# One layer of a vision tower: direct rows for the last head's scores, reordered direct rows of the solve's result, and zero products in TensorE's waits

## The chip, the cores and the metric

The kernel runs on one NeuronCore of a Trainium2 chip, in one launch. The metric is the device time of one execution in microseconds (us). The profile comes from one execution of its own; "span" is the time from the first to the last instruction in it.

## The reference

The input is 16 images of 96x96 pixels with 3 channels. What is computed, cut to what matters here:

```python
# h: patches (16x16 pixels) @ W_lin + bias, class token ahead, + position: 16 x 37 x 256
q, k, v = silu(causal_conv4(h @ Wq)), silu(causal_conv4(h @ Wk)), silu(causal_conv4(h @ Wv))
# 8 heads; q, k: 128 wide, v: 64 wide; q and k L2-normalised; gate alpha, beta for each token and head
def step(state, inp):
    retained = einsum('bhvk,bhk->bhv', state, k_t)
    state = a4 * (state - b4 * retained[..., None] * k_t) + b4 * v_t[..., None] * k_t
    return state, einsum('bhvk,bhk->bhv', state, q_t)
out = scan(step, 0, ...)                      # over the 37 tokens of each image
out = out * rsqrt(mean(out * out) + eps) * o_norm_w * silu(h @ Wg)
h = layernorm(h + out @ Wo)
h = layernorm(h + int8_quantized_matmul(h, weight_q) * scale + bias)
```

## The kernel before, in words

There are 16 sequences of 37 tokens, 592 tokens in all, and 8 heads. The work runs in stages, each engine has its instructions in an order written out by hand, and semaphores join them.

**Scores.** For each head `h` TensorE computes keys and queries (`project`, L983), VectorE and ScalarE convolve and squash them, and `scores(h)` (L995) makes for each sequence the products of its keys with its keys and queries: 37 rows of 74 numbers. They lie in PSUM `SC` with the token in the partition; ScalarE's `copy_e(h)` (L514) brings them to SBUF `e_sb[h % 3]`, where each half of the partitions (0 to 36 and 64 to 100, the "parity" `par`) holds 8 sequences side by side.

**The turn.** The solve wants another layout, `X` of 128 partitions: one partition for each pair of a sequence and a head, holding all its 37x74 numbers. So `e_store` (L288) writes each half to DRAM (`e_rows`), and `x_read` (L292) reads the 16 partitions of a head back. For heads 0 to 6 SP issues both stores and, one head later, the read. For head 7 SP issues one store and ScalarE's queue the other, and the read waits for both (`late_e_stored`).

**The solve.** VectorE scales `X` by the decays and then runs 36 steps `solve(s)`, s from 36 down to 1, of two operations each (L792, L795). Each step needs a column `Ls` that ScalarE scales (`scaled_l`, L538); ScalarE makes these in three batches (s 36 to 29, 28 to 20, 19 to 1), with work for TensorE between them. Rows of the result are scaled into `Wout[j]` as they are final: j = 0, 1, 2 by GpSimd (`row_out`, L440), j = 3, 4 by VectorE (`late_row_out`, L802). Piece 3 holds rows 4 to 7, piece 4 rows 0 to 3.

**The turn back.** `Wt` has the token in the partition again. Pieces 0 to 2 go through DRAM (`w_store` L296, `w_read` L300). Pieces 3 and 4 go row by row, from SBUF straight to SBUF, one DMA for each row and parity (`w_row`, L305): 8 on SP's queue for parity 0, 8 on ScalarE's for parity 1. SP's order is store 2, wait, read 2, rows of piece 3, rows of piece 4.

**TensorE meanwhile.** After the scores it computes values and gates (`from_h` L1018), the convolution of the values (`v_convolved` L1029), transposes (L1047), norms (L1037), and puts the residual into PSUM (L1102). Then `keep_busy` (L1106) multiplies a tile of zeros, 128x512 in bf16, into a bank that nobody reads: 29 products in 11 portions that wait for `solve_step`, then 18 more after `wout_made[4]`. These are 47 in all. Only then comes `output(0)` (L1120), which needs the whole of `Wt`.

**The end.** `output(i)` for i = 0 to 7 makes one pair of heads for half of the tokens. ScalarE squares it (`square_o`, L632), VectorE gates it (`gated`, L818), TensorE sums the squares (`square_sums`, L1130), and ScalarE takes logarithm and exponential (L637, L641). VectorE's `normed(i)` (L835) gives what `out_project(i, tiles)` (L1139) multiplies, for five tiles of up to 128 tokens. Then come, in three groups of tiles (0 and 1; 2 and 3; 4), a layer norm (`stats`, L855 and L844 to L846), quantisation, transposes (`q_trans`, L1147; clipped by VectorE, L877), the int8 product (`ffn`, L1153), a second layer norm and the stores.

```python
            for s in range(12, 1, -1):
                pe.wait_ge(solve_step, steps_before(s))
                keep_busy(3 if s > 5 else 2)
            pe.wait_ge(wout_made[NOUT - 1], 1)
            keep_busy(18)
            output(0)
```

Of the kernel before, what the change touches and what calls it, by code (L numbers as in the profile page):

```python
# [15 lines left out]
P = 128  # L16
NSEQ, T = 16, 37
NCP = NSEQ // 2
SEAT = 64
NTOK = NSEQ * T  # L20
HSEQ = NSEQ // 2
HTOK = HSEQ * T
# [5 lines left out]
H, KD, VD = 8, 128, 64  # L28
# [4 lines left out]
XW = 2 * T  # L33
# [12 lines left out]
OUT_ROWS = ((28, T), (18, 28), (8, 18), (4, 8), (0, 4))  # L46
NDRAM = 3
NOUT = len(OUT_ROWS)
# [23 lines left out]
def vit_layer(nc, xT, wlin, wq, wk, wv, wg, wab, wo, pos, vecs, taps, adt, onw, idn, wffn, fvec, out):  # L72
    with ExitStack() as ctx:
# [6 lines left out]
        def sem(name):  # L80
            return ctx.enter_context(nc.semaphore(name))
# [152 lines left out]
        unit_taken = sem("unit_taken")  # L234
        vdiag_made = sem("vdiag_made")
        vconv_done = sem("vconv_done")
        late_e_stored = sem("late_e_stored")
        xv_copied = sem("xv_copied")
        l_scaled = sem("l_scaled")
        v_silu = sem("v_silu")  # L240
# [46 lines left out]
        def e_store(q, h, par):  # L287
            return q.dma_start(e_rows[h, par].rearrange("n s c -> s n c"),  # L288
                               e_sb[h % 3][par * SEAT:par * SEAT + DROWS, :].rearrange("s (n c) -> s n c", c=XW))

        def x_read(q, h):
            return q.dma_start(X[h:P:H, :, :, :].rearrange("p s x t -> p (s x t)"),  # L292
                               e_rows[h].rearrange("x n s c -> (x n) (s c)")[:, 0:T * XW])

        def w_store(q, j, par):
            return q.dma_start(w_rows[j][par].rearrange("s p t -> p s t"), Wout[j][par * SEAT:(par + 1) * SEAT, :, :])  # L296

# [11 lines left out]
        @block.sync  # L309
        def _(sp):  # L310
            for j in range(NF):
                sp.dma_start(x_sb[:, 0, j, :], xT[0, j]).then_inc(patch_loaded[j], 16)
                sp.dma_start(wlin_sb[:, j, :], wlin[j]).then_inc(patch_loaded[j], 16)
            for j in range(NF):
                sp.dma_start(x_sb[:, 1, j, :], xT[1, j]).then_inc(late_patch_loaded[j], 16)
            for p in range(NPAIR):
                sp.dma_start(wkq_sb[:, 0, p, :, :], wk[p]).then_inc(wk_loaded[p], 16)
                sp.dma_start(wkq_sb[:, 1, p, :, :], wq[p]).then_inc(wq_loaded[p], 16)
            sp.dma_start(ident[:, :], idn).then_inc(ident_loaded, 16)
            sp.dma_start(wv_sb[:, :, :, :], wv).then_inc(wv_loaded, 16)  # L320

            sp.wait_ge(z_copied, 1)
            sp.dma_start(z_rows, z_sb[:, :]).then_inc(z_stored, 16)
            sp.wait_ge(z_stored, 16)
            for par in range(2):
                p = slice(par * SEAT, (par + 1) * SEAT)
                for row, z in ((0, za), (BETA_ROW, zb)):
                    sp.dma_start(z[p, :], z_rows[row:row + H, :].rearrange("h (n x t) -> x n h t", x=2, t=T)[par]).then_inc(z_loaded, 16)
            sp.dma_start(wg_sb[:, :, :, :], wg).then_inc(wg_loaded, 16)
            sp.dma_start(wo_sb[:, :, :], wo).then_inc(tail_loaded, 16)  # L330
            sp.dma_start(wf8[:, :], wffn).then_inc(tail_loaded, 16)
            sp.dma_start(fv_sb[:, :, :], fvec.unsqueeze(0).broadcast_to([P, 2, D])).then_inc(tail_loaded, 16)
            sp.dma_start(onw_sb[:, :], onw).then_inc(tail_loaded, 16)

            for h in range(H + 1):
                if h < H:
                    sp.wait_ge(e_copied, h + 1)
                    e_store(sp, h, 0).then_inc(e_stored[h % 2], 16)
                    if h < H - 1:
                        e_store(sp, h, 1).then_inc(e_stored[h % 2], 16)  # L340
                if h > 0:
                    if h < H:
                        sp.wait_ge(e_stored[(h - 1) % 2], 32 * ((h - 1) // 2 + 1))
                    else:
                        sp.wait_ge(e_stored[1], 16 * H - 16)
                        sp.wait_ge(late_e_stored, 16)
                    x_read(sp, h - 1).then_inc(x_loaded, 16)

            for j in range(NDRAM):
                sp.wait_ge(wout_made[j], 1)  # L350
                for par in range(2):
                    w_store(sp, j, par).then_inc(w_stored[j], 16)
                sp.wait_ge(w_stored[j], 32)
                for par in range(2):
                    w_read(sp, j, par).then_inc(w_early, 16)
            for j in range(NDRAM, NOUT):
                sp.wait_ge(wout_made[j], 1)
                for s in range(*OUT_ROWS[j]):
                    w_row(sp, j, 0, s).then_inc(w_last, 16)

            sp.wait_ge(res_made, 2)
            sp.dma_start(out[0:2 * P, :].rearrange("(n p) d -> p n d", p=P), res[:, 0:2, :]).then_inc(stored, 16)
            sp.wait_ge(late_res_made, 2)
            sp.dma_start(out[2 * P:4 * P, :].rearrange("(n p) d -> p n d", p=P), res[:, 2:4, :]).then_inc(stored, 16)
            sp.wait_ge(late_res_made, 3)
            sp.dma_start(out[4 * P:NTOK, :], res[0:TAIL, 4, :]).then_inc(stored, 16)
            sp.wait_ge(stored, 16 * 3)
# [120 lines left out]
        def _(act):  # L488
# [115 lines left out]
            copy_xv(0)  # L604
            copy_e(7)
            act.wait_ge(e_copied, H)
            e_store(act, H - 1, 1).then_inc(late_e_stored, 16)
            copy_xv(1)
            silu_v(0)
            copy_xv(2)  # L610
# [99 lines left out]
        def _(dve):  # L710
# [51 lines left out]
            dve.wait_ge(zeroed, N_ZEROED)  # L762
            dve.tensor_tensor_scan(dec[:, :], alpha[:, :, :].rearrange("p s t -> p (s t)"), diag[:, :], 0.0, ALU.mult, ALU.add).then_inc(decay_scanned, 1)

            dve.wait_ge(x_loaded, 16 * H)
            x_flat = X[:, :, :, :].rearrange("p s x t -> p (s x t)")
            dve.tensor_scalar(n2c[:, :], x_flat[:, 0:T * XW:XW + 1], EPS_NORM2, None, ALU.max).then_inc(solve_pre, 1)
            dve.wait_ge(solve_pre, 1)
# [188 lines left out]
        def _(pe):  # L957
# [146 lines left out]
            def keep_busy(count):  # L1104
                for _ in range(count):
                    pe.matmul(PO[0], warm[:, 0:P], warm[:, :], start=True, stop=True)  # L1106

            def output(i):
                p, half = i % NPAIR, i // NPAIR
                pe.wait_ge(v_copied, NPAIR)  # L1110
                pe.wait_ge(w_early, W_READS)
                pe.wait_ge(w_last, W_DIRECT)
                if i > 0:
                    pe.wait_ge(og_made, 2 * i - 1)
                for n in range(half * NCP // 2, (half + 1) * NCP // 2):
                    for s in range(2):
                        r = slice(s * SEAT, s * SEAT + T)
                        at = (n - half * NCP // 2) * T
                        for h in range(2):
                            mm = pe.matmul(PO[(2 * i + s) % 3][h * VD:(h + 1) * VD, at:at + T], Vt[r, p, n, h * VD:(h + 1) * VD],  # L1120
                                           Wt[r, n, 2 * p + h, :], start=True, stop=True)
                mm.then_inc(o_done, 1)
# [37 lines left out]
            pe.wait_ge(wout_made[NOUT - 1], 1)  # L1160
            keep_busy(18)
            output(0)
            output(1)
            square_sums(0)
            output(2)
# [13 lines left out]
            for i in range(1, NPAIR):  # L1179
                out_project(i, (0, 1))  # L1180
            out_project(4, (2, 3))
            out_project(5, (2, 3))
            out_project(6, (2,))
            out_project(7, (2,))
# [56 lines left out]
```

## Time and profile before

| | us |
|---|---|
| median of 2 timed runs | 164.45 |
| the two runs | 162.72 and 166.18 |
| the profiled execution, its own time | 162.53 |
| its span | 160.7 |
| TensorE busy (share of the span) | 139.8 (87%) |
| VectorE busy | 104.4 (65%) |
| ScalarE busy | 76.2 (47%) |
| mean granted TensorE clock, share of full speed | 0.959 |

How to read the views: a timeline line is start, duration, engine, line of the kernel, operation, output<-inputs, count; the bracket at its end is how long the engine sat idle before it, and what released it. "SPq" and "ACTq" are the issue of DMAs by SP and by ScalarE. In the list of one line's instructions, the three durations are minimum, median and maximum, then the first and last start. "PEld" is TensorE's loading of weights, which overlaps its products. A matmul's duration has the way through the array in it, so the distance from start to start is what a row of them costs.

### The profile page before, as it was taken

What the parts mean: (1) busy time and instruction counts of PE and PEld (TensorE: products, weight loads), DVE (VectorE), ACT (ScalarE), POOL (GpSimd) and SP (SyncE); (2) the same over time, 40 slices, a digit from 0 to 9 for tenths busy, and PEclk for the clock granted to TensorE, in tenths of its full rate; (3) what the DMA queues carried; (4) which work ended last, traced back from release to release, by engine and by line L of the source; (5) the groups of instructions that cost most, each with busy time, mean ns of one, the idle gap of its engine ahead of it and who ended that gap; (6) DMA issues with size and microseconds to landing.
All of it is one profiled execution on the core that took longest, in us unless ns stands there. A gap on an engine that the chain in (4) does not pass through costs nothing.

```text
span 160.7 us, 2855 instructions
## 1 busy us (share of the span) xinstructions
PE 139.8 (87%) x1042; PEld 89.7 (56%) x1043; DVE 104.4 (65%) x232; ACT 76.2 (47%) x157; POOL 58.2 (36%) x76
## 2 busy tenths in 40 slices
PE   7999999999999999799999999979977888792410
PEld 2677746556566566576868865464435546561200
DVE  0120349996897789954979989996004448478693
ACT  2100136466547567613666297530313579745520
POOL 8200100099999999801960010020000000056702
PEclk9999999999999999999999999999999999998555
DMA  4999802720441244551002102121300000000012
GB/s 127 295 265 325 324 28 67 286 57 8 97 102 41 62 106 100 100 104 44 0 0 42 42 4 47 47 39 40 48 11 2 4 0 6 0 0 0 0 65 86
DMA packets 18324, 12.14 MB, mean 76 GB/s; under 512 B 13396, under 2 KB 16548, under 8 KB 18124
## 3 DMA queue, kind: packets, MB, share of 16 engines
q1 hardware_dynamic: 16550, 11.64, 26.5%
q10 hardware_dynamic: 1760, 0.31, 1.1%
q8 instruction: 8, 0.13, 0.3%
q14 instruction: 6, 0.05, 0.1%
HBM read 8.73 MB, written 3.07 MB: 73 GB/s over the span
## 4 chain that ended last, share of the span: by engine, by line
PE 70%; DVE 12%; ACT 11%; issue 3%; POOL 1%; DVEq 0%; ACTq 0%
PE PB L983 20%; PE PB L1029 10%; PE PB L1018 9%; PE PB L969 8%; PE PB L1106 6%; PE SC L995 5%; DVE conv L737 3%; PE PB L1037 3%; PE SC L1047 2%; ACT squares L632 2%; ACT L641 2%; DVE squares L818 2%; PE PB L1102 2%; PE PB L960 1%; ACT squares L641 1%
## 5 line engine op out<-in xcount | busy, mean ns | idle before, releaser
L737 DVE SCALAR_TENSOR_TENSOR conv<-PB,tap_sb,conv 128x576 f32<-128x576 f32 (+2 forms) x48 | 37.7, 799 | 10.0 <-ACT conv L503 8.7
L983 PE MATMUL PB<-hT,wkq_sb 128*128 128x80 f32 (+3 forms) x132 | 36.3, 429 | 0.0
L983 PEld LDWEIGHTS PB<-hT,wkq_sb 128*128 128x128 f32 x132 | 20.7, 190 | 15.8 <-issue 14.8
L503 ACT ACTIVATE conv<-PB,tap_sb 128x592 f32<-128x592 f32 x16 | 12.1, 754 | 26.8 <-PE PB L983 26.8
L460 POOL TENSOR_TENSOR rs<-ve,mhalf_c 128x2 f32<-128x2 f32 (+1 forms) x6 | 4.1, 677 | 40.8 <-DVE ve L846 40.7
L1029 PE MATMUL PB<-xv,vdiag 128*128 128x296 f32 (+3 forms) x64 | 16.1, 404 | 0.0
L792 DVE TENSOR_TENSOR tmp<-X,Ls 128x36 f32<-128x36 f32 (+17 forms) x36 | 14.5, 402 | 2.4 <-ACT Ls L538 1.2
L795 DVE TENSOR_TENSOR X<-X,tmp 128x36 f32<-128x36 f32 (+17 forms) x36 | 15.2, 421 | 1.2
L1029 PEld LDWEIGHTS PB<-xv,vdiag 128*128 128x128 f32 x64 | 11.8, 190 | 2.9
L508 ACT ACTIVATE KQ<-conv 128x592 f32<-128x592 f32 x16 | 11.2, 700 | 3.1 <-DVE conv L737 3.1
L969 PE MATMUL PB<-x_sb,wlin_sb 128*128 128x288 f32 x48 | 12.2, 410 | 0.0
L1139 PE MATMUL PB<-wo_sb,squares 128*128 128x256 f32 (+1 forms) x40 | 9.5, 385 | 1.8 <-DVE squares L835 1.8
L818 DVE TENSOR_TENSOR squares<-PB,gateT 128x148 f32<-128x148 f32 x11 | 3.1, 307 | 12.1 <-ACT squares L632 12.0
L969 PEld LDWEIGHTS PB<-x_sb,wlin_sb 128*128 128x128 f32 x48 | 9.0, 192 | 3.4 <-DMA wlin_sb<-wlin 1.0
L995 PE MATMUL SC<-KQ 128*37 128x74 f32 x256 | 9.8, 229 | 1.2 <-ACT KQ L508 0.8
L1106 PE MATMUL PB<-warm 128*128 128x512 bf16 x46 | 10.1, 379 | 0.1
L430 POOL TENSOR_TENSOR nk<-n2c,half_c 128x37 f32<-128x37 f32 x1 | 6.8, 6837 | 7.9 <-DVE cs L772 7.9
L440 POOL TENSOR_TENSOR Wout<-X,rn 128x81 f32<-128x81 f32 (+2 forms) x3 | 1.9, 630 | 21.3 <-DVE X L795 21.3
L995 PEld LDWEIGHTS SC<-KQ 128*37 128x37 f32 x256 | 8.4, 114 | 2.0 <-ACT KQ L508 1.0
L1139 PEld LDWEIGHTS PB<-wo_sb,squares 128*128 128x128 f32 (+1 forms) x40 | 7.0, 182 | 4.3 <-issue 3.0
L1018 PE MATMUL PB<-hT,wv_sb 128*128 128x512 f32 (+1 forms) x32 | 9.3, 435 | 0.0
L399 POOL TENSOR_SCALAR vdiag<-ident,tap_sb 128x128 f32<-128x128 f32 x16 | 9.3, 620 | 0.0
(117 smaller groups left out, 211.9 us busy)
## 6 DMA issues: line engine op xcount, KB each, us to landing
x_sb<-xT SPq DMA_DIRECT2D x12, 144.0 KB, 3.3
e_rows<-e_sb SPq DMA_DIRECT2D x15, 111.0 KB, 2.9
X<-e_rows SPq DMA_DIRECT2D x8, 171.1 KB, 3.3
wkq_sb<-wk SPq DMA_DIRECT2D x4, 256.0 KB, 5.4
wkq_sb<-wq SPq DMA_DIRECT2D x4, 256.0 KB, 5.6
wlin_sb<-wlin SPq DMA_DIRECT2D x6, 128.0 KB, 3.4
wv_sb<-wv SPq DMA_DIRECT2D x1, 512.0 KB, 5.9
wg_sb<-wg SPq DMA_DIRECT2D x1, 512.0 KB, 3.7
```

Source lines behind the costliest of these rows:

```text
L503: act.activation(conv[c % 3][:, :], bank_of(c), ACT.Copy, scale=tap_sb[:, i:i + 1]).then_inc(conv0_made, 1)
L508: act.activation(KQ[:, c // 2, :, c % 2, :], conv[c % 3][:, :].rearrange("p (n t) -> p n t", t=T), ACT.Silu).then_inc(silu_done, 1)
L737: dve.scalar_tensor_tensor(y[:, :, d:], x[:, :, 0:T - d], tap_sb[:, i:i + 1], y[:, :, d:], ALU.mult, ALU.add).then_inc(tapped, 1)
L792: dve.tensor_tensor(part, X[:, s:s + 1, 1, s:T].broadcast_to([P, s, rows]), Ls[:, s, 0:s].unsqueeze(2).broadcast_to([P, s, rows]), ALU.mul ...
L795: dve.tensor_tensor(X[:, 0:s, 1, s:T], X[:, 0:s, 1, s:T], part, ALU.subtract).then_inc(solve_step, 1)
L969: mm = pe.matmul(PB[m][:, half, 0:HPATCH], wlin_sb[:, j, m * P:(m + 1) * P], x_sb[:, half, j, :], start=(j == 0), stop=(j == NF - 1))
L983: mm = pe.matmul(flat((c + 2) % 3)[:, lo:hi], wkq_sb[:, x, p, k, h * KD:(h + 1) * KD], hT[:, k, lo:hi], start=(k == 0), stop=(k == DC - 1))
L995: mm = pe.matmul(SC[s * SEAT:s * SEAT + T, n // 4, (n % 4) * XW:(n % 4 + 1) * XW], KQ[:, h, 2 * n + s, 0, :], KQ[:, h, 2 * n + s, :, :].re ...
L1018: mm = pe.matmul(flat(u % 3)[:, lo:hi], wt[:, p, k, :], hT[:, k, lo:hi], start=(k == 0), stop=(k == DC - 1))
L1029: mm = pe.matmul(y[:, :, d:], vdiag[:, p * KS + d, :], x[:, :, 0:T - d], start=(d == 0), stop=(d == KS - 1))
L1106: pe.matmul(PO[0], warm[:, 0:P], warm[:, :], start=True, stop=True)
L1139: mm = pe.matmul(PX[n], OT[:, p, t], wo_sb[:, p, :], start=False, stop=(last and n != 0))
```

## The change

It does three things.

1. Head 7's scores go straight from `e_sb` to `X`, without DRAM: `x_direct` copies one sequence's 37 pieces of 74 numbers into one partition of `X`. There are 16 such DMAs of 37x74 numbers (10.7 KB), 8 of parity 0 on SP's queue and 8 of parity 1 on ScalarE's. SP's read of head 6 stands in the middle of its eight.
2. On SP's queue the four direct rows of piece 3 come ahead of the wait for the stores of piece 2 and of their two reads.
3. `stay_awake(count)` multiplies zeros, 216 columns in bf16, into a part of `SC` that nobody reads: 8 products between `output(0)` and `output(1)`, and 24 ahead of `out_project(5, (2, 3))`. The 47 products of `keep_busy` stay.

```diff
+        def x_direct(q, h, par, n):
+            to = (par * NCP + n) * H + h
+            return q.dma_start(X[to:to + 1, :, :, :].rearrange("p s x t -> p (s x t)"),
+                               e_sb[h % 3][par * SEAT:par * SEAT + T, n * XW:(n + 1) * XW])
...
+            for h in range(H - 1):
+                sp.wait_ge(e_copied, h + 1)
+                for par in range(2):
+                    e_store(sp, h, par).then_inc(e_stored[h % 2], 16)
                 if h > 0:
-                    if h < H:
-                        sp.wait_ge(e_stored[(h - 1) % 2], 32 * ((h - 1) // 2 + 1))
-                    else:
-                        sp.wait_ge(e_stored[1], 16 * H - 16)
-                        sp.wait_ge(late_e_stored, 16)
+                    sp.wait_ge(e_stored[(h - 1) % 2], 32 * ((h - 1) // 2 + 1))
                     x_read(sp, h - 1).then_inc(x_loaded, 16)
+            sp.wait_ge(e_copied, H)
+            for n in range(NCP // 2):
+                x_direct(sp, H - 1, 0, n).then_inc(x_direct_loaded, 16)
+            sp.wait_ge(e_stored[0], 16 * H)
+            x_read(sp, H - 2).then_inc(x_loaded, 16)
+            for n in range(NCP // 2, NCP):
+                x_direct(sp, H - 1, 0, n).then_inc(x_direct_loaded, 16)
...
             for j in range(NDRAM):
                 sp.wait_ge(wout_made[j], 1)
                 for par in range(2):
                     w_store(sp, j, par).then_inc(w_stored[j], 16)
-                sp.wait_ge(w_stored[j], 32)
-                for par in range(2):
-                    w_read(sp, j, par).then_inc(w_early, 16)
-            for j in range(NDRAM, NOUT):
-                sp.wait_ge(wout_made[j], 1)
-                for s in range(*OUT_ROWS[j]):
-                    w_row(sp, j, 0, s).then_inc(w_last, 16)
+                if j < NDRAM - 1:
+                    rows_back(j)
+            rows_direct(NDRAM)
+            rows_back(NDRAM - 1)
+            rows_direct(NDRAM + 1)
...
             copy_e(7)
             act.wait_ge(e_copied, H)
-            e_store(act, H - 1, 1).then_inc(late_e_stored, 16)
+            for n in range(NCP):
+                x_direct(act, H - 1, 1, n).then_inc(x_direct_loaded, 16)
             copy_xv(1)
...
-            dve.wait_ge(x_loaded, 16 * H)
+            dve.wait_ge(x_loaded, 16 * (H - 1))
+            dve.wait_ge(x_direct_loaded, 16 * 2 * NCP)
...
+            def stay_awake(count):
+                for _ in range(count):
+                    pe.matmul(SC[:, 1, HTOK:512], warm[:, 0:P], warm[:, 0:512 - HTOK], start=True, stop=True)
...
             output(0)
+            stay_awake(8)
             output(1)
...
             out_project(4, (2, 3))
+            stay_awake(24)
             out_project(5, (2, 3))
```

`rows_back(j)` holds the wait for `w_stored[j]` and the two `w_read`, `rows_direct(j)` the wait for `wout_made[j]` and its four `w_row`, as they stood before.

SP's queue from the last two reads of scores to the direct rows, in the kernel before (L288 and L292 are the store and the read of scores, L296 and L300 those of result pieces, L305 a direct row):

```order
54 L288 DMA e_rows<-e_sb 48x8x74 [waits e_copied]
55 L292 DMA X<-e_rows 16x2738 [waits e_stored0]
56 L292 DMA X<-e_rows 16x2738 [waits late_e_stored,e_stored1]
```

```order
65 L296 DMA w_rows<-Wout 64x10x37 [waits wout_made2]
66 L296 DMA w_rows<-Wout 64x10x37
67 L300 DMA Wt<-w_rows 10x2368 [waits w_stored2]
68 L300 DMA Wt<-w_rows 10x2368
69 L305 DMA Wt<-Wout 1x64x37 [waits wout_made3]
70 L305 DMA Wt<-Wout 1x64x37 x3
71 L305 DMA Wt<-Wout 1x64x37 [waits wout_made4]
72 L305 DMA Wt<-Wout 1x64x37 x3
```

The same two places of SP's queue in the changed kernel (L297 is the direct copy of scores, L301, L305 and L310 are what L296, L300 and L305 were):

```order
54 L297 DMA X<-e_sb 1x37x74 [waits e_copied]
55 L297 DMA X<-e_sb 1x37x74 x3
56 L292 DMA X<-e_rows 16x2738 [waits e_stored0]
57 L297 DMA X<-e_sb 1x37x74 x4
```

```order
66 L301 DMA w_rows<-Wout 64x10x37 [waits wout_made2]
67 L301 DMA w_rows<-Wout 64x10x37
68 L310 DMA Wt<-Wout 1x64x37 [waits wout_made3]
69 L310 DMA Wt<-Wout 1x64x37 x3
70 L305 DMA Wt<-w_rows 10x2368 [waits w_stored2]
71 L305 DMA Wt<-w_rows 10x2368
72 L310 DMA Wt<-Wout 1x64x37 [waits wout_made4]
73 L310 DMA Wt<-Wout 1x64x37 x3
```

The last store and its read gave way to eight direct copies around the read of head 6, and the four rows of piece 3 moved ahead of the wait for `w_stored2`.

TensorE's queue in the middle of the output projections, before (L1130 sums squares, L1139 is `out_project`, L1147 the transposes behind it):

```order
160 L1130 MATMUL SC<-squares,blk 128x296
161 L1139 MATMUL PB<-wo_sb,squares 128x256 x12
162 L1139 MATMUL PB<-wo_sb,squares 80x256 x2
163 L1139 MATMUL PB<-wo_sb,squares 128x256 x2
164 L1139 MATMUL PB<-wo_sb,squares 80x256 x2
165 L1147 MATMUL PB<-idb,wlin_sb 128x128 x4
```

And in the changed kernel (L1150, L1159 and L1167 are what L1130, L1139 and L1147 were, L1126 is `stay_awake`):

```order
161 L1150 MATMUL SC<-squares,blk 128x296
162 L1159 MATMUL PB<-wo_sb,squares 128x256 x8
163 L1126 MATMUL SC<-warm 128x216 x24
164 L1159 MATMUL PB<-wo_sb,squares 128x256 x4
165 L1159 MATMUL PB<-wo_sb,squares 80x256 x2
166 L1159 MATMUL PB<-wo_sb,squares 128x256 x2
167 L1159 MATMUL PB<-wo_sb,squares 80x256 x2
168 L1167 MATMUL PB<-idb,wlin_sb 128x128 x4
```

The 24 zero products stand behind the eighth of the twelve; every later product is queued behind them.

## Rows read from the trace of the kernel before

**Rows 1.** The chain that ended last, 67 to 120 us: start, duration, engine and line.

```profile
67.40 2.32 PE PB L1018 x8
...
75.71 3.87 PE PB L1029 x16
...
106.48 2.49 PE PB L1102 x20
...
109.03 10.09 PE PB L1106 x46
119.12 0.65 PE PB L1120 x32
```

**Rows 2.** Timeline of VectorE, 62 to 122 us.

```profile
74.65 0.20 DVE L767 TENSOR_SCALAR n2c<-X 128x37 f32<-128x37 f32 x1 [4.15 <-DMA X<-e_rows]
...
83.61 0.42 DVE L792 TENSOR_TENSOR tmp<-X,Ls 128x252 f32<-128x252 f32 x1 [0.60 <-ACT Ls L538]
...
93.40 0.52 DVE L792 TENSOR_TENSOR tmp<-X,Ls 128x342 f32<-128x342 f32 x1 [0.57 <-ACT Ls L538]
...
111.33 0.31 DVE L802 TENSOR_TENSOR Wout<-X,rn 128x148 f32<-128x148 f32 x1
```

**Rows 3.** Line L1106, the zero products of `keep_busy`: durations, first and last start.

```profile
L1106 PEld LDWEIGHTS PB<-warm x47: 98/98/98, 108.7 to 118.5; 128*128 128x128 bf16 x47
L1106 PE MATMUL PB<-warm x46: 379/379/379, 109.0 to 118.7; 128*128 128x512 bf16 x46
```

**Rows 4.** Timeline of SP's DMA issues, 68 to 118 us.

```profile
68.14 0.30 SPq L288 DMA_DIRECT2D e_rows<-e_sb  x1
68.58 3.73 SPq L292 DMA_DIRECT2D X<-e_rows  x2
...
111.17 0.65 SPq L300 DMA_DIRECT2D Wt<-w_rows  x2
111.86 5.37 SPq L305 DMA_DIRECT2D Wt<-Wout  x8
```

**Rows 5.** From issue to landing, the direct rows of line L305.

```profile
DMA to landing us min/median/max: 2.1/2.7/3.8
```

**Rows 6.** Timeline of ScalarE's DMA issues, 62 to 122 us.

```profile
68.14 0.37 ACTq L288 DMA_DIRECT2D e_rows<-e_sb  x1
...
109.10 5.05 ACTq L305 DMA_DIRECT2D Wt<-Wout  x8
```

**Rows 7.** From issue to landing, the reads of scores, line L292.

```profile
DMA to landing us min/median/max: 2.8/3.3/4.4
```

**Rows 8.** Timeline of TensorE, 120 to 154 us.

```profile
120.65 0.25 PE L1120 MATMUL SC<-Wt,wkq_sb 37*64 37x37 f32 x2 [0.93 <-DVE squares L818]
...
135.03 3.62 PE L1139 MATMUL PB<-wo_sb,squares 128*128 128x256 f32 x16
139.47 1.10 PE L1139 MATMUL PB<-wo_sb,squares 128*128 128x256 f32 x4 [0.82 <-DVE squares L835]
140.94 3.69 PE L1139 MATMUL PB<-wo_sb,squares 128*128 128x256 f32 x16 [0.37 <-DVE squares L835]
...
146.13 0.61 PE L1153 MATMUL PB<-wf,wlin_sb 128*128 128x256 bf16 x4 [0.38 <-DVE wlin_sb L877]
...
151.36 1.03 PE L1153 MATMUL PB<-wf,wlin_sb 128*128 128x256 bf16 x4 [0.39 <-DVE wlin_sb L877]
```

**Rows 9.** Timeline of VectorE, 143 to 147 us.

```profile
143.77 0.74 DVE L855 BATCH_NORM_STATS2 st<-PB 128x6 f32<-128x256 f32 x2
...
144.84 0.42 DVE L855 BATCH_NORM_STATS2 st<-PB 80x6 f32<-80x256 f32 x1
...
145.79 0.49 DVE L877 TENSOR_SCALAR wlin_sb<-PB 128x256 bf16<-128x256 bf16 x2
```

**Rows 10.** The page's granted TensorE clock, the span in 40 equal slices, in tenths.

```profile
PEclk9999999999999999999999999999999999998555
```

**Rows 11.** Busy time by stretch; the clock stands behind POOL's column.

```profile
147.60:147.80 0.20, 0.00 (x0) 0.00 (x0) 0.20 (x2) 0.20 (x1) 0.20 (x1) 0.73 0.00 0
```

More of the change, by code:

```diff
@@ L236, in vit_layer @@
         vconv_done = sem("vconv_done")
-        late_e_stored = sem("late_e_stored")
+        x_direct_loaded = sem("x_direct_loaded")
         xv_copied = sem("xv_copied")
@@ L333, in _, with rows_back, rows_direct @@
             sp.dma_start(onw_sb[:, :], onw).then_inc(tail_loaded, 16)
-            for h in range(H + 1):
-                if h < H:
[L337 to L340, printed above, removed]
-                if h > 0:
-                    if h < H:
-                        sp.wait_ge(e_stored[(h - 1) % 2], 32 * ((h - 1) // 2 + 1))
-                    else:
-                        sp.wait_ge(e_stored[1], 16 * H - 16)
-                        sp.wait_ge(late_e_stored, 16)
-                    x_read(sp, h - 1).then_inc(x_loaded, 16)
+            for h in range(H - 1):
+                sp.wait_ge(e_copied, h + 1)
+                for par in range(2):
+                    e_store(sp, h, par).then_inc(e_stored[h % 2], 16)
+                if h > 0:
+                    sp.wait_ge(e_stored[(h - 1) % 2], 32 * ((h - 1) // 2 + 1))
+                    x_read(sp, h - 1).then_inc(x_loaded, 16)
+            sp.wait_ge(e_copied, H)
[5 more added lines that the diff above has]
+                x_direct(sp, H - 1, 0, n).then_inc(x_direct_loaded, 16)
+            def rows_back(j):
+                sp.wait_ge(w_stored[j], 32)
+                for par in range(2):
+                    w_read(sp, j, par).then_inc(w_early, 16)
+            def rows_direct(j):
+                sp.wait_ge(wout_made[j], 1)
+                for s in range(*OUT_ROWS[j]):
+                    w_row(sp, j, 0, s).then_inc(w_last, 16)
             for j in range(NDRAM):
```

## The prediction

> **What bounds the kernel now.** I read three views in this order: the chain that ended last, for the place of each change; the timelines of the two DMA queues and of VectorE, for what each edit can move; and the list of the zero products' starts, for what TensorE does while the DMAs land.
>
> The chain lies on TensorE from 67.40 us, when the scores of head 7 are done, to the residual at 106.48, and on from 109.03 through the zero products of `keep_busy` to `output(0)` at 119.12 [rows 1]. VectorE's solve runs beside it from 74.65 to 111.64 (111.33 and 0.31) [rows 2]. The reader is to see that the solve and its DMAs are beside the chain, not on it. The zero products start from 109.0 to 118.7, and the weight loads, 47 of them, from 108.7 to 118.5: a start every 9.8/46 = 0.213 us, without a hole [rows 3]. So TensorE reaches them late, when most of the waits inside them are long met, and 47 x 0.213 = 10.0 us after 109.03 is 119.0. Whatever the DMAs do, `output(0)` can't start before 118.7 + 0.213 = 118.93, and it starts at 119.05 to 119.12. The last of SP's direct rows is issued at 111.86 + 5.37 - 0.67 = 116.6 [rows 4] and lands 2.1 us later or more [rows 5], at 118.7 or later. The two bounds, zero products and last row, all but coincide.
>
> **Direct scores of head 7.** Removed are a store on each queue (0.30 and 0.37 us [rows 4, 6]), the wait for both to land and the read behind it. That read was issued at 68.58 + 3.73 - 0.5 = 71.8 and let VectorE go at 74.65 [rows 2, 4]. Added are 16 direct copies. The trace has none of this form. The nearest row is the direct row of the result, also to one partition: ScalarE issues eight in 5.05 us, 0.63 each [rows 6]. The store of scores bounds it from below with 0.30. I take 0.6. ScalarE then starts its last at 68.14 + 7 x 0.6 = 72.3, and SP, with the read of head 6 (0.5) in between, at 68.14 + 7 x 0.6 + 0.5 = 72.8; 2.7 us to landing [rows 5] gives 75.5. `X` would be whole 0.9 us later than before. At 0.30 each and 2.1 to landing the last would be at 72.9, which the read of head 6, issued then at 69.3 and landing within 2.8 to 4.4 [rows 7], puts at 73.7 at most: 0.9 us earlier. At 0.63 and 3.8 it is 76.8, or 2.2 later.
>
> None of this reaches the end. VectorE waits for ScalarE's columns twice, 0.60 us at 83.61 and 0.57 at 93.40 [rows 2]. These columns stand in ScalarE's order behind copies that wait for TensorE, so an earlier `X` only lengthens those waits, and a later one is swallowed up to 0.60 + 0.57 = 1.17 us. Beyond that the last piece would be late, and it has room of its own: TensorE comes to its wait for that piece after 29 zero products, at 109.03 + 29 x 0.213 = 115.2, 3.6 us after it is made, and the rows land over 1 us ahead of 118.93 (below). So a delay of 2.2 us still costs nothing. What is queued behind ScalarE's eight issues is the copy of the second unit of values. ScalarE is free at 68.14 + 8 x 0.63 = 73.2 instead of 68.5, and TensorE needs the copy (0.7 us) at 75.71 [rows 1]: 1.8 us of cover. It would be gone at (75.71 - 0.7 - 68.14)/8 = 0.86 us for an issue. Cost: 0.
>
> **Reordered rows.** The four rows of piece 3 (0.67 each by 5.37/8, so 2.7 us [rows 4]) go into the time from 109.1 to 111.8 in which SP waited for the stores. The reads follow until 112.4, then four rows until 115.1 instead of 117.23. The last is issued at 114.4 and lands at 117.1 with 2.7, 118.2 with 3.8. That is 2.1 us earlier. ScalarE's own last row, issued at 109.10 + 5.05 - 0.63 = 113.5, lands by 117.3 [rows 5, 6]. But the 47 zero products still end at 118.93. The gain is what the start lay behind them, 119.05 - 118.93 = 0.12 us. Bounds: 0, and 0.19 if the chain's 119.12 is taken. I take 0.12.
>
> **Eight zero products behind `output(0)`.** TensorE sits idle there for 0.93 us, until 120.65 [rows 8]. How far apart do such products start? They have 216 columns where those of `keep_busy` have 512 at 0.213, so 0.090 by columns. The weight load of 98 ns [rows 3] runs beside the product ahead of it: the twenty f32 products of the residual, each with a load of its own, take 2.49 us, 0.125 each [rows 1]. Bounds are 0.090 and, load and product one after the other, 0.188. I take 0.10, near the overlapped row. The eight take 0.8 us and fit into 0.93. Cost 0; at 0.188 they take 1.5 us and cost 0.6.
>
> The Trainium skill, in "TensorE: Matmul & The Clock Gate", section "Back-to-back issue gap", gives a warm gap of N/2.4 + 2.5 ns, 93 ns for 216 columns. An estimate by that page is 2.2 us for 24 products where I take 2.4, and the sum would be 0.2 us lower.
>
> **24 zero products ahead of `out_project(5, (2, 3))`.** This is the one term that costs. The sixteen records at 135.03 end at 138.65; their last starts 0.38 before that (the duration of a product in [rows 3]), so the next product could start at 138.5. The following four started at 139.47 after 0.82 us of idleness, and sixteen more at 140.94 after 0.37, until 144.63 [rows 8]. With 24 x 0.10 = 2.4 in between, the four start at 138.5 + 2.4 = 140.9, take 4 x 0.22 = 0.9 and hand over at 141.8, 0.86 us later than 140.94; the idleness of 0.37 is already used up in this. Tile 4 is then whole at 144.63 + 0.86 = 145.49. VectorE's statistics of tile 4 started at 144.84 [rows 9], a cover of 0.21, so with the 0.05 of a signal they start at 145.54 and everything behind them 0.7 later. Tile 3 (twelve of the sixteen records, 143.7 before, 144.6 after) asks for only 0.5. The clipping at 145.79 stands behind them in VectorE's order with 0.1 of room [rows 9], and from there the chain runs on to the end over it. I take 0.6 us. At 0.090 each it is 0.4, at 0.188 it is 24 x 0.088 = 2.1 more, 2.7.
>
> **The sum.** Against the profiled execution's own 162.53: 0 - 0.12 + 0 + 0.6 = 163.0 us. That execution agrees with one of the two timed runs (162.72); the median of the two, 164.45, is 1.2% above it because the other took 166.18. What the other did, the profile can't show. I forecast by the profile and keep that spread in the range.
>
> **Rivals.**
>
> *The zero products run long (slower).* Place: TensorE's queue ahead of `out_project(5, (2, 3))`. If each costs load and product in series, the sum is 162.53 - 0.12 + 0.6 (the eight) + 2.7 (the 24) = 165.7. The cost grows with 32 products times their distance; it passes 2%, 3.25 us, at about 0.196 us each. Half of the full clock would make them 0.18 by columns and also double the twenty records behind them, 0.22 each: 4.4 us more, 169 or so. For it: nothing in the trace has this short bf16 form. Against: the f32 products at 0.125 and a clock at its full level in the first 36 of 40 slices, up to 144.6 us [rows 10].
>
> *The clock (faster).* In the profile TensorE's clock is at its full level, 2.4 GHz, until 147.6, falls there to half, 1.2 GHz (0.73 in the stretch of the fall [rows 11]), after TensorE had been idle since 146.74, and the same four products take 1.03 instead of 0.61 us [rows 8]. If the added products carried the full level on, the tail would gain 0.42, some 0.2 for its other small products, in all 0.6: 162.4. And if the run of 166.18 was one that lost the clock in a wait between 119 and 145 us, such runs would vanish: the time stays 163.0, but the kernel before would measure 164.45 or more. Against: the last idle time, from 146.7 on, is not filled by the change. The same page of the Trainium skill, section "The HAM clock gate", says that the throttled state is the default and activity releases it; by that rule the fillers help wherever a wait lowered the clock, and the trace agrees only for the fall at 147.6.
>
> *The DMAs were the bound (faster).* If `output(0)` followed the last row and not the zero products, it would start at 117.2, 1.9 us earlier: 161.1. For: the coincidence at 119. Against: the unbroken starts up to 118.7.
>
> *The direct copies are slow (slightly slower).* If they took over 0.86 us to issue or landed after 78 us, `X` or TensorE's values would be late; with 1.0 us each TensorE loses 1.1: 164.1.
>
> *The reorder and the direct scores do nothing at all* is nearly my forecast itself, since 0.12 is all I grant them.
>
> **How the numbers follow.** Forecast, 162.5 to 163.9: 0.58. Products run long, 164.5 to 166: 0.10. A median that includes runs like 166.18: 0.10. The clock held in the tail, about 162.4: 0.10. DMAs the bound, 161.1: 0.05. Direct copies slow, about 164.1: 0.07. A range from 161.7 to 166.3 leaves out the DMA rival and the upper half of the two slow cases, somewhat under 0.2. About 2% is what a measurement of this kernel tells from no change. Faster by more than that takes the DMA rival or a kernel before that stays near 166: 0.10. Slower by more takes the long products or the slow runs at their upper ends: 0.09. The rest, 0.81, is within.
>
> **What would show it.** Right: the zero products of `keep_busy` still start every 0.213 us up to about 118.7 and `output(0)` at 118.9 to 119.1, although the last direct row is issued at about 114.4; VectorE's two waits for `Ls` grow or shrink as `X` comes earlier or later, while the solve steps behind 93.4 stay within 0.5 us; the 24 products take 2.2 to 2.6 us; the statistics of tile 4 start near 145.5. Wrong: `output(0)` before 118.5, a distance of zero products above 0.12, `n2c` later than 77, or a clock below 1.0 before 145 us.

## The result, and the profile after

The changed kernel takes 170.68 us (median of 11 executions, 170.07 to 171.88), the kernel before 163.1 (median of 10): 1.045 times as long, 95% interval 1.040 to 1.050. The forecast was 163.0 us, with a range up to 166.3. Executions of the kernel before lie in two groups, here 162.7 to 163.3 us and 164.8 to 166.2; in the sets of runs below, where each execution's mean granted TensorE clock is on record, the first group holds it (0.953 and up) and the second doesn't (0.934 and under). The ratio leaves out only the slowest, 166.18; against the first group alone, 162.9 us, it is 1.048. Of the changed kernel no execution holds the clock (0.904 to 0.925).

| us | before | after |
|---|---|---|
| profiled execution | 162.53 | 171.54 |
| its span | 160.7 | 169.7 |
| head 7's scores begin to move | 68.14 | 68.11 |
| `X` whole, `n2c` starts | 74.65 | 80.53 |
| last piece of `Wout` starts | 111.33 | 116.12 |
| SP starts its last direct row | 116.6 | 119.25 |
| `output(0)` starts | 119.05 | 122.78 |
| last projection ends | 144.63 | 154.06 |
| mean granted clock | 0.959 | 0.906 |

Read first where `X` comes from, in timelines. The DMA issues of SP and of ScalarE after the change, and VectorE's first operation on `X`, answer to [rows 2, 4, 6]:

```profile
68.11 2.55 SPq L297 DMA_DIRECT2D X<-e_sb  x4
70.70 0.58 SPq L292 DMA_DIRECT2D X<-e_rows  x1
71.32 2.87 SPq L297 DMA_DIRECT2D X<-e_sb  x4
...
113.89 2.44 SPq L310 DMA_DIRECT2D Wt<-Wout  x4
116.37 0.94 SPq L305 DMA_DIRECT2D Wt<-w_rows  x2
117.36 2.49 SPq L310 DMA_DIRECT2D Wt<-Wout  x4
```

```profile
68.11 7.18 ACTq L297 DMA_DIRECT2D X<-e_sb  x8
```

```profile
80.53 0.19 DVE L783 TENSOR_SCALAR n2c<-X 128x37 f32<-128x37 f32 x1 [10.12 <-DMA X<-e_sb]
```

The issues cost about what was forecast on SP, 0.64 to 0.72 each on average, and more on ScalarE, 0.90 on average, one of them 1.49. Yet the last is issued at 74.7, and `X` is whole 5.8 us after that. What passes on the DMA engines in that time stands in the last two columns of the busy times by stretch (share of the 16 engines, GB/s):

```profile
70.00:72.00 2.00, 2.00 (x10) 1.54 (x10) 0.41 (x1) 0.00 (x0) 0.00 (x0) 1.00 0.08 18
72.00:74.00 2.00, 2.00 (x9) 1.48 (x8) 0.00 (x0) 0.00 (x0) 0.00 (x0) 1.00 0.32 99
74.00:76.00 2.00, 1.68 (x7) 0.81 (x6) 0.00 (x0) 0.66 (x2) 0.00 (x0) 1.00 0.07 17
76.00:78.00 2.00, 1.86 (x8) 1.53 (x9) 0.00 (x0) 1.12 (x2) 0.00 (x0) 1.00 0.08 18
78.00:80.00 2.00, 2.00 (x10) 1.59 (x9) 0.00 (x0) 0.00 (x0) 0.00 (x0) 1.00 0.08 18
```

The reader is to see a flat 17 to 18 GB/s from 70 to 80 us (head 6's read passes in between), with a share of 0.07 to 0.08 busy, little over one engine of sixteen (0.06). In the kernel before, where the scores of both heads passed through DRAM, the engines moved 88 to 113 GB/s from 68 to 74 us. The 16 copies hold 16 x 37 x 296 B = 175 KB, and at 18 GB/s that is 9.7 us: the whole time.

What follows is TensorE, which before had run through its zero products without a hole [rows 3]; its timeline:

```profile
109.66 6.21 PE L1122 MATMUL PB<-warm 128*128 128x512 bf16 x28
116.49 4.06 PE L1122 MATMUL PB<-warm 128*128 128x512 bf16 x18 [0.63 <-DVE Wout L818]
122.78 0.67 PE L1140 MATMUL PB<-Wt,wkq_sb 37*64 37x37 f32 x32 [2.23 <-DMA Wt<-Wout]
```

It runs out of zero products: it waits 0.63 us for the last piece and 2.23 us for its rows. And then the clock answers to [rows 10] (busy times by stretch; the clock is the third column from the end):

```profile
122.80:124.20 1.40, 1.40 (x40) 1.21 (x40) 0.29 (x2) 0.48 (x2) 0.00 (x0) 1.00 0.04 12
124.20:144.70 20.50, 20.43 (x250) 13.81 (x249) 9.52 (x29) 12.26 (x30) 0.00 (x0) 0.50 0.01 2
144.70:154.00 9.30, 9.30 (x59) 7.93 (x59) 5.27 (x18) 4.64 (x10) 2.27 (x3) 1.00 0.00 0
```

For 20.5 us the granted clock is at half, 1.2 GHz instead of 2.4, through all output products but the first and half of the projections. The last projections, behind the 24 zero products, run at the full clock again:

```profile
149.56 4.50 PE L1159 MATMUL PB<-wo_sb,squares 128*128 128x256 f32 x20
```

Of the 9.0 us between the two profiled executions, `output(0)` starts 3.7 later, and from there to the end of the projections it takes 31.3 us instead of 25.6, 5.7 more; the part behind them is 0.4 shorter. The run with scores through DRAM (next section), with the same zero products and a full clock, takes 26.2 from `output(0)` to there. So 5.1 of the 5.7 are the half clock, in an execution 0.9 above the median, and 0.6 the zero products, most of which the last part gives back.

### The profile page after: what moved, and what is told of

Read it like the earlier page. It is cut to its first block, busy times and chain, and to the rows that moved or that the text cites. A ratio compares the mean times of both kernels' runs of the same rounds, so it can differ in the third digit from the quotient of the medians.

```text
span 169.7 us, 2932 instructions
## 1 busy us (share of the span) xinstructions
PE 150.7 (89%) x1074; PEld 98.7 (58%) x1075; DVE 105.2 (62%) x232; ACT 76.2 (45%) x157; POOL 58.3 (34%) x76
## 4 chain that ended last, share of the span: by engine, by line
PE 63%; DVE 18%; ACT 6%; ACTq 4%; SPq 3%; issue 2%; DMA 2%; POOL 0%; DVEq 0%
PE PB L999 18%; PE PB L985 7%; PE PB L1045 7%; PE SC L1150 6%; PE PB L1159 6%; DVE X L811 5%; PE SC L1011 5%; DVE tmp L808 5%; ACTq L297 4%; PE PB L1140 3%; DVE conv L752 3%; SPq L310 2%; DMA Wt<-Wout 2%; PE SC L1126 2%; PE SC L1140 2%
## 5 line engine op out<-in xcount | busy, mean ns | idle before, releaser
L1159 PE MATMUL PB<-wo_sb,squares 128*128 128x256 f32 (+1 forms) x40 | 10.8, 428 | 0.0
L1150 PE MATMUL SC<-squares,blk 128*128 128x296 f32 x16 | 10.7, 768 | 0.0
L1140 PEld LDWEIGHTS PB<-Wt,wkq_sb 37*64 37x64 f32 x176 | 7.2, 202 | 5.9 <-issue 5.9
L552 ACT ACTIVATE Ls<-X,cs 128x36 f32<-128x36 f32 (+35 forms) x36 | 8.1, 312 | 5.1 <-DVE X L794 5.1
L1140 PE MATMUL PB<-Wt,wkq_sb 37*64 37x37 f32 x176 | 8.2, 287 | 2.2 <-DMA Wt<-Wout 2.2
L1159 PEld LDWEIGHTS PB<-wo_sb,squares 128*128 128x128 f32 (+1 forms) x40 | 8.5, 213 | 2.2 <-issue 0.7
```

Of the source, the lines that this page charges most:

```text
L1150: pe.matmul(PSS, blk[:, :], osq[i % 2], start=True, stop=True).then_inc(ss_done, 1)
L1159: mm = pe.matmul(PX[n], OT[:, p, t], wo_sb[:, p, :], start=False, stop=(last and n != 0))
```

## The experiments

My theory after the result: the direct scores are the whole loss, in two steps, a late `X` and a clock that falls behind the wait it opens. Times below are medians; the kernel before, run beside each set, took 162.9 to 163.1 (162.8 to 162.9 on average where its clock held).

**Scores through DRAM again, all else as changed.** The edit, in SP's queue (ScalarE issues the other store, VectorE waits for eight reads):

```diff
-            for n in range(NCP // 2):
-                x_direct(sp, H - 1, 0, n).then_inc(x_direct_loaded, 16)
+            e_store(sp, H - 1, 0).then_inc(e_stored[1], 16)
             sp.wait_ge(e_stored[0], 16 * H)
             x_read(sp, H - 2).then_inc(x_loaded, 16)
-            for n in range(NCP // 2, NCP):
-                x_direct(sp, H - 1, 0, n).then_inc(x_direct_loaded, 16)
+            sp.wait_ge(e_stored[1], 16 * H - 16)
+            sp.wait_ge(late_e_stored, 16)
+            x_read(sp, H - 1).then_inc(x_loaded, 16)
```

> The changed kernel with head 7's scores through DRAM again (one store on each queue, then the read); the reordered rows and both groups of zero products stay. Theory A (the direct scores are the whole loss: they make X whole at 80.5 instead of 74.65, the last row lands late, and the clock falls in the wait that this opens): VectorE's n2c at 74.6 to 74.9, output(0) at 118.9 to 119.1, clock full until about 147, and 162.5 to 163.5 us. Rival B (the zero products or the reorder carry part of the loss): over 165 us although X is whole at 74.7.

Measured: 163.42 us, ratio to the kernel before 1.001 (0.998 to 1.005). `n2c` at 74.84, `output(0)` at 119.27, 0.17 above the window. Three of the ten executions are at a clock of 0.931 (164.8 to 165.3). Rival B is out: the loss comes with the direct scores.

**The direct scores alone.**

```diff
-                if j < NDRAM - 1:
-                    rows_back(j)
+                rows_back(j)
             rows_direct(NDRAM)
-            rows_back(NDRAM - 1)
             rows_direct(NDRAM + 1)
...
-            stay_awake(8)
...
-            stay_awake(24)
```

> The kernel before with nothing but head 7's direct scores: SP's order of the rows as before, no added zero products. Theory A: n2c at about 80.5; the last row now lands about 2 us later still than in the changed kernel, since SP issues piece 3 only behind the two reads, so output(0) at 122.8 to 125; 169 to 173 us. Rival B: under 167 us.

Measured: 171.26 us, ratio 1.049 (1.044 to 1.054), `n2c` at 81.10, `output(0)` at 124.01. This execution's scores began to move 0.47 later than in the changed kernel's profile, so like for like `output(0)` is 0.8 us later without the reordered rows: where the rows are the bound, the reorder does pay. The forecast for this run was about 2. SP's last row is issued 2.0 later, like for like (121.8 against 119.25), but `output(0)` follows it by 2.3 us here and by 3.5 in the changed kernel.

**36 of the 37 pieces.** The last token's scores of head 7 are left out: GpSimd writes a constant in their place ahead of the scores, and both queues wait for that.

```diff
-            return q.dma_start(X[to:to + 1, :, :, :].rearrange("p s x t -> p (s x t)"),
-                               e_sb[h % 3][par * SEAT:par * SEAT + T, n * XW:(n + 1) * XW])
+            return q.dma_start(X[to:to + 1, 0:T - 1, :, :].rearrange("p s x t -> p (s x t)"),
+                               e_sb[h % 3][par * SEAT:par * SEAT + T - 1, n * XW:(n + 1) * XW])
```

> The changed kernel with 36 of the 37 pieces in each direct copy; the last piece is a constant, so the last token's scores of head 7 are left out. The number of copies and of their issues stays at 16. Theory C (a copy of 37 pieces runs on one DMA engine, since 37 has no other divisor up to 16; 36 has 12): the rate from 70 to 80 us rises well above 18 GB/s, n2c between 75 and 77, output(0) at about 119, 162.5 to 164 us. Rival D (each small copy costs by itself, whatever its pieces): n2c at 80 to 80.5 and 169 to 172 us.

Measured: 163.51 us in the one execution whose clock held and 166.95 to 167.47 in three where it fell. From the trace, one of the three, SP's issues and VectorE's first operation on `X`:

```profile
69.07 3.53 SPq L298 DMA_DIRECT2D X<-e_sb  x4
73.25 3.02 SPq L298 DMA_DIRECT2D X<-e_sb  x4
77.96 0.19 DVE L787 TENSOR_SCALAR n2c<-X 128x37 f32<-128x37 f32 x1 [6.59 <-DMA X<-e_sb]
```

`n2c` is 8.9 us behind the first issue instead of 12.4. One piece in 37 fewer, 3.5 us sooner: rival D is out. The window I had named for `n2c` was missed by a microsecond, and this execution's first issue itself stands 0.96 later than in the changed kernel. Here TensorE comes to `output(0)` (120.43) without a wait, and the clock falls all the same, between 125 and 127 us.

**48 pieces, computing the whole.** 37 cannot be split, but the source has 48 rows to give, and `X` gets room for 48; the solve's scratch `tmp` lies in the eleven rows behind the 37th, and another tensor in a tile that is free by then.

```diff
-        X = sb("X", [P, T, 2, T])
-        tmp = sb("tmp", [P, 19 * 18])
+        X = sb("X", [P, DROWS, 2, T])
+        tmp = X[:, T:DROWS, :, :].rearrange("p s x t -> p (s x t)")
...
-                               e_sb[h % 3][par * SEAT:par * SEAT + T, n * XW:(n + 1) * XW])
+                               e_sb[h % 3][par * SEAT:par * SEAT + DROWS, n * XW:(n + 1) * XW])
```

> The changed kernel, whole in what it computes, with 48 pieces in each direct copy: X has room for 48 rows, and the rows behind the 37th, which hold nothing of use, are written over by the solve's scratch. Theory C (the divisor of the count of pieces sets how many DMA engines a copy uses: 37 has one, 36 has 12, 48 has 16): no flat stretch at 18 GB/s; what stays is the issue time, 0.65 to 0.9 us each, so the last copy is issued 6 to 7 us behind the first and n2c starts 8.5 to 9.5 us behind the first issue (before: 6.5, changed kernel: 12.4), 163 to 164 us where the clock holds and some 3.5 us more where it falls. Rival D (more pieces cost more): n2c over 12 us behind the first issue, over 170 us.

Measured: 163.09 us, ratio 1.001 (0.997 to 1.004); one of the ten executions lost the clock (0.923, 166.53). 30% more bytes, and all of the loss is gone. From this kernel's trace, SP's issues, VectorE's first operation on `X`, and busy times by stretch (the last two columns are DMA share and GB/s):

```profile
68.26 3.19 SPq L297 DMA_DIRECT2D X<-e_sb  x4
71.50 0.59 SPq L292 DMA_DIRECT2D X<-e_rows  x1
72.13 2.50 SPq L297 DMA_DIRECT2D X<-e_sb  x4
```

```profile
76.58 0.19 DVE L783 TENSOR_SCALAR n2c<-X 128x37 f32<-128x37 f32 x1 [5.96 <-DMA X<-e_sb]
```

```profile
70.00:72.00 2.00, 2.00 (x10) 1.60 (x9) 0.62 (x1) 0.00 (x0) 0.00 (x0) 1.00 0.15 29
...
74.00:76.00 2.00, 2.00 (x10) 1.22 (x9) 0.00 (x0) 1.36 (x3) 0.00 (x0) 1.00 0.19 38
76.00:78.00 2.00, 2.00 (x10) 1.60 (x9) 1.35 (x4) 0.54 (x1) 0.49 (x1) 1.00 0.00 0
```

The landing now follows the issues (the last at 74.0, `n2c` 2.6 us later), at a rate of up to 38 GB/s. `X` is whole 8.3 us behind the first issue, just under my window of 8.5 to 9.5, and still 1.8 later than by the two steps through DRAM (6.5): what is left is the issue time of 16 copies. That delay costs nothing that the times show, as the forecast had it for a delay up to 2.2: `output(0)` starts at 119.17.

The Trainium skill has the rule, in "DMA: Bandwidth & Descriptors", section "Why a DMA increments its semaphore by 16 and not by 1": a hardware-generated DMA uses the largest number of engines, at most 16, that divides the slowest dimension of both sides. By it 37 pieces get one engine, 36 get 12, 48 and the 64 of a result row get 16. The three runs agree with it in their order and in the flat 18 GB/s; that it is exactly 12 and 16 engines no view here shows.

**Longer warm-up ahead of `output(0)`.**

```diff
-            keep_busy(18)
+            keep_busy(30)
```

> The changed kernel with 30 instead of 18 zero products ahead of output(0), 12 x 0.213 = 2.6 us more, which cover TensorE's idle time of 2.23 us there and end some 0.3 us behind the last landing. Theory E (this idle time is what lets the clock fall to half at 124.2, and the half clock costs 4 to 5 us up to 144.7): clock full until the tail, output(0) at 122.8 to 123.2, 166 to 168 us. Rival F (the thin stage of output products lowers the clock whatever is ahead of it): the clock falls anyway, 170 to 172 us.

Measured: 167.13 and 167.49 us at a mean clock of 0.971, 170.73 and 170.83 at 0.923. Both theories hold in part. With the wait filled the clock holds in two of four executions, which take 4.4 us more than an undisturbed kernel before. In the other two it falls, and in the profiled one it fell at about 129 us, five microseconds into the output products, although TensorE had come to `output(0)` (123.82) without a wait (busy times by stretch):

```profile
128.00:130.00 2.00, 1.60 (x38) 1.09 (x35) 0.90 (x3) 1.14 (x4) 0.00 (x0) 0.85 0.00 0
130.00:132.00 2.00, 2.00 (x33) 1.22 (x34) 1.00 (x3) 0.70 (x4) 0.00 (x0) 0.50 0.03 8
```

So the stage itself can lower it.

**The reordered rows alone.** The kernel before with SP's new order, nothing else (written with the change's helpers).

```diff
+            rows_direct(NDRAM)
             rows_back(NDRAM - 1)
-            rows_direct(NDRAM)
             rows_direct(NDRAM + 1)
```

> The kernel before with nothing but SP's reordered rows. My theory: SP's last direct row is issued about 2 us earlier, output(0) still starts right behind the 47 zero products; 162.6 to 163.0 us where the clock holds, 0 to 0.2 us under the kernel before. Rival (the rows were the bound): 160.5 to 161.5 us.

Measured: 162.74 us, ratio 0.998 (0.996 to 1.001); three of twelve executions lost the clock. SP's last row is issued 1.5 us sooner (115.1 instead of 116.6) and `output(0)` doesn't move. SP's issues, then TensorE's timeline, in this kernel's trace (L1138 is `output`):

```profile
109.16 2.43 SPq L310 DMA_DIRECT2D Wt<-Wout  x4
111.63 1.21 SPq L305 DMA_DIRECT2D Wt<-w_rows  x2
112.89 2.79 SPq L310 DMA_DIRECT2D Wt<-Wout  x4
```

```profile
108.86 10.31 PE L1120 MATMUL PB<-warm 128*128 128x512 bf16 x47
119.10 0.67 PE L1138 MATMUL PB<-Wt,wkq_sb 37*64 37x37 f32 x32
```

**The reorder with half of the last zero products.**

```diff
-            keep_busy(18)
+            keep_busy(9)
```

> The same with 9 instead of 18 zero products behind the last piece, 9 x 0.213 = 1.9 us fewer. My theory (zero products and rows bound the start together, and the reorder made room only on one side): output(0) at 117.0 to 117.8 and 160.8 to 161.7 us where the clock holds. Rival (something else holds output(0) at 119): no gain, 162.5 to 163 us.

Measured: 164.18 us, ratio 1.007 (1.004 to 1.010): slower by less than 1%, and neither theory had it. From TensorE's timeline:

```profile
118.54 0.67 PE L1138 MATMUL PB<-Wt,wkq_sb 37*64 37x37 f32 x32 [0.50 <-DMA Wt<-Wout]
```

This execution runs 0.8 us later from the scores on than the one with all the products, so like for like `output(0)` did come sooner, by 1.4; but the mean clock is 0.897 to 0.933 in all twelve executions, against three of twelve with all 18 products. The nine zero products that looked like a delay were what let the clock hold in nine executions of twelve.

**Zero products in the gaps of the output products.** Scores through DRAM, reordered rows, 8 zero products behind `output(0)` as in the change, and these:

```diff
+            def hold(count):
+                for _ in range(count):
+                    pe.matmul(BANK[2][:, 0:216], warm[:, 0:P], warm[:, 0:216], start=False, stop=False)
...
+            hold(4)
             output(2)
             square_sums(1)
```

and so ahead of each output up to `output(7)`; nothing in the projections. They add zeros to a tile of the residual.

> The kernel before with SP's reordered rows, 8 zero products behind output(0) and 4 ahead of each of output(2) to output(7), which add zeros to a tile of the residual; scores through DRAM. They fill TensorE's gaps of 0.4 us in the stage of output products. Theory G (these gaps let the clock fall in 11 of 30 executions of the kernel before, 1.6 to 3.7 us each): no execution below a mean clock of 0.95, 162.4 to 163.2 us, narrow. Rival (the gaps are not what lowers it): a quarter or more of the executions at 0.90 to 0.93 and 164.5 to 166.5 us.

Measured: 162.93 us, 162.53 to 163.51 over 12 executions, mean clock 0.959 to 0.969 in each. In the 17 executions of the kernel before beside it, six lie at 0.907 to 0.934 and take 164.1 to 166.3 us. Theory G holds, and it is the products in the gaps: with the 8 behind `output(0)` and 24 in the projections, but none in the gaps, three of ten executions had lost the clock. The ratio is 0.999 (0.996 to 1.002). The eleven executions before that hold average 162.85 and these twelve 162.93, 0.1 us apart, so the products cost next to nothing.

**The same with a shorter warm-up.**

```diff
-            keep_busy(18)
+            keep_busy(12)
```

> The same with 12 instead of 18 zero products behind the last piece, 1.3 us fewer. Theory G: the clock holds although fewer products lie ahead, output(0) at about 118.3, bound by the rows; 162.0 to 162.6 us. Rival (what lies ahead of output(0) decides, as the run with 9 products and its falls in every execution says): mean clock 0.90 to 0.93 in most executions, 163.5 to 164.5 us.

Measured: 161.67 us (161.23 to 162.04), ratio 0.992 (0.990 to 0.995), clock 0.964 to 0.968 in all six executions: the fastest version here, by 0.8%, under 2% but with an interval that doesn't reach 1. It is faster than my window (162.0 at the least): the six products fewer are worth their whole 1.28 us, 162.93 to 161.67, and `output(0)` still starts right behind the zero products and not behind the rows. Its TensorE timeline, from the zero products to the first `hold` (L1128):

```profile
111.83 5.99 PE L1120 MATMUL PB<-warm 128*128 128x512 bf16 x27
117.75 0.67 PE L1142 MATMUL PB<-Wt,wkq_sb 37*64 37x37 f32 x32
118.36 0.91 PE L1124 MATMUL SC<-warm 128*128 128x216 bf16 x8
120.55 0.53 PE L1128 MATMUL PB<-warm 128*128 128x216 bf16 x4
```

**The changed kernel with its clock held:** direct copies of 37 pieces, a longer warm-up, and `hold` as above.

```diff
-            keep_busy(18)
+            keep_busy(30)
...
+            hold(4)
             output(2)
```

> The changed kernel, direct copies of 37 pieces included, with 30 instead of 18 zero products ahead of output(0) and 4 ahead of each of output(2) to output(7). Only the clock's part of the loss is taken away: the late X stays. Theory: the clock holds in every execution, mean clock 0.97, 167.0 to 167.8 us, so that the loss of 7.6 us splits into some 4.3 for the late rows and 3.4 for the clock. Rival (the products' gaps do not decide): some executions at 0.92 and 170.5 to 171 us, as with 30 products alone.

Measured: 167.34 us (167.15 to 167.58), ratio 1.028 (1.025 to 1.030), mean clock 0.962 to 0.971. From TensorE's timeline, the last zero products and `output(0)`:

```profile
116.86 6.65 PE L1122 MATMUL PB<-warm 128*128 128x512 bf16 x30 [0.71 <-DVE Wout L818]
123.44 0.67 PE L1144 MATMUL PB<-Wt,wkq_sb 37*64 37x37 f32 x32
```

So of the 7.8 us that the changed kernel lies above the 162.9 of an undisturbed kernel before, the clock makes at least 3.3. At most 4.4 are the late rows, for `output(0)` now follows the longer warm-up and stands some 0.4 later, like for like, than in the changed kernel (123.44 in an execution 0.25 late, against 122.78).

## Why the prediction was wrong

*Direct scores: wrong, and this term is the whole error. It was put at 0 and cost nearly all of the 7.8 us, the clock that fell behind it included.* The step that failed is "The nearest row is the direct row of the result", from which I took the landing (2.1 to 3.8 us) as well as the issue. The issue was near (forecast 0.6, measured 0.64 to 0.90). The landing wasn't: a result row is read from 64 partitions, a score copy from 37, and the runs with 36 and 48 show that this number decides the rate. The last copy was issued at 74.7 and `X` was whole 5.8 us after it, at 80.5 instead of 75.5 or, at worst, 76.8. I had priced a copy by its form and never by what all of them together carry; my bounds could not hold it.

*The copy of values behind ScalarE's issues: the cost of 0 was wrong too, without effect on the time.* The cover was to be gone at 0.86 us for an issue, and the mean was 0.90. TensorE waited for that copy:

```profile
76.14 4.07 PE L1045 MATMUL PB<-xv,vdiag 128*128 128x296 f32 x16 [0.46 <-ACT xv L537]
```

Its residual starts at 107.11 instead of 106.48. The rows were later still, so the time doesn't show it.

*The cover of a late `X`: right.* Its two waits swallowed what they could: 5.88 us at `n2c` are 4.79 at the last piece of `Wout` (111.33 to 116.12). Two waits and the room of the rows were worth 2.2 us in the forecast; 5.9 less 2.2 is 3.7, and `output(0)` is 3.73 late. That it fits so closely is luck: the last row was issued at 119.25, where the forecast's 114.4 and the 4.79 put it, but landed 3.5 us later, near the worst of [rows 5]. The copy with 48 pieces, 1.8 late, costs nothing.

*The rival of slow copies had the right place and the wrong size.* It had "landed after 78 us" as its point and priced 1.1 us, by the issue. It carried no clock. I had priced a half clock only for the case that the zero products run long, and otherwise looked at it as a gain for the fillers, although I had written that the zero products end with the last row: any delay behind them leaves TensorE idle ahead of the stage in which it waits in every step.

*Reordered rows: right.* 0 to 0.2 us; in the executions whose clock holds the means are 162.71 with them and 162.80 without, 0.1 apart, which these runs don't tell from nothing. The floor of 118.93 for `output(0)` was low: the last zero product starts at 118.79 in the run with the reorder alone, and `output(0)` 0.31 behind it, not 0.213.

*`output(0)` bound by the 47 zero products, with the rows close behind: right, with a wrong reading of the products.* The rows alone, 1.5 us sooner, moved nothing. With 9 products fewer as well the rows were the bound, 1.4 us sooner, and the clock was the price.

*The fillers: right in sign, priced too high.* A distance of 0.0925 us (2.22/24, from 138.71 to 140.93 in the run with scores through DRAM) where I took 0.10; the statistics of tile 4 start at 145.46, forecast 145.54. The clipping is 0.36 later than in the run with the reorder alone (146.21 and 145.85), of which 0.17 stands at `output(0)` already: 0.2 us, not 0.6. The statistics came as forecast, so the clipping had more room than I gave it. TensorE's timeline of that run, the 24 zero products and the projections behind them:

```profile
138.71 2.38 PE L1124 MATMUL SC<-warm 128*128 128x216 bf16 x24
140.93 4.50 PE L1157 MATMUL PB<-wo_sb,squares 128*128 128x256 f32 x20
```

*The spread of the kernel before: it was the clock.* In the three sets, the 38 executions at 0.953 and up take 162.4 to 163.4 us and the 24 at 0.934 and under 163.8 to 166.3. The rival that named it was right, but its fillers stood in the wrong place. Those of the change did not keep the clock: with scores through DRAM three of ten executions are at 0.931. Those in the gaps did.

Left open: why the direct copies' issue costs twice that of a store with ten times the pieces (0.30 [rows 4]), why a run's clock falls for 10 us in one execution (the profiled one with 9 products fewer) and for 20 in another, and where it fell in those executions of the kernel before that lost it, of which no trace was kept.

## What to carry to other kernels

Before a transfer is cut into direct copies, look at the count of its outermost pieces: at 37 sixteen copies together moved 18 GB/s, and padding to 48 took the whole loss away with 30% more bytes. Products of zeros that end just as the awaited data lands may be holding the clock; if their end or the data moves, look for the clock next, and put the fillers into the gaps of the thin stage itself. A price taken from a row of the same form holds for the issue, and for the landing only if the shape is the same.

## What the hardware showed that was not expected

With a wait of 2.23 us ahead of the output products, TensorE's mean clock was at 0.925 or under in all 11 executions, and in the profiled one it stood at half for 20.5 us. That wait isn't needed for it: with it filled by 12 more zero products the clock fell in two of four executions, in the profiled one in the midst of the stage, and the kernel before, whose profile shows no such wait, lost it in 11 of 30. Four products of 216 zero columns in each gap of some 0.4 us were enough to hold it in all 22 executions of three kernels. And sixteen DMAs from 37 partitions to one ran at 18 GB/s together, while those from 48 kept up with their issue.
